# Query and key rows kept in DRAM as they are read, and loaded in four pieces by group of heads

### Which function is being tuned?

```python
NL, D, H, DFF = (6, 128, 16, 512)
HD = D // H
...
for i in range(NL):
    xn = _adaln(x, noise_emb, n1_w[i], n1_b[i])
    qkv = xn @ qkv_w[i].T
    q, k, v = jnp.split(qkv, 3, axis=-1)
    q = _rope(q.reshape(B, L, H, HD))
    k = _rope(k.reshape(B, L, H, HD))
    v = v.reshape(B, L, H, HD)
    a = _attn(q, k, v, src_mask).reshape(B, L, D) @ so_w[i].T
    x = x + a
    xn = _adaln(x, noise_emb, n2_w[i], n2_b[i])
    q = _rope((xn @ cq_w[i].T).reshape(B, L, H, HD))
    k = _rope((context @ ck_w[i].T).reshape(B, LC, H, HD))
    v = (context @ cv_w[i].T).reshape(B, LC, H, HD)
    a = _attn(q, k, v, ctx_mask).reshape(B, L, D) @ co_w[i].T
    x = x + a
    xn = _adaln(x, noise_emb, n3_w[i], n3_b[i])
    h = jax.nn.gelu(xn @ f1_w[i].T + f1_b[i], approximate=False)
    x = x + (h @ f2_w[i].T + f2_b[i])
```

### Which lines change?

- The scratch tensors in DRAM have the shape of the rows: unit (half of the partitions), row, pair of heads, token. The columns of the query and key weights and of the tables of angles are permuted to suit (`features`), and a store of all 128 partitions becomes two of 64.
- The mask row of the keys and the three rows beside it (and four unused) lie in the scratch of the keys, written once ahead of the layers, and come with every load: 56 rows in place of 48, and no load of the mask on its own.
- `load_rows` takes the place of `load_queries` and `load_keys`: four pieces for a visit, two pairs of heads each, four transfers each. A run in DRAM is 2 KB where it was 1 KB. Piece k waits for group k's scores of two visits ago, and from the third on for the piece two before it; the score matmuls of a group wait for its piece alone. The first piece waits for all stores of the visit.
- All tables of places are new (only some lines of them are shown).

```diff
+ROWS_STORED = 56
...
-            sp.dma_start(a["neg_mask"], m.negmask[:]).then_inc(neg_out, 16)
             sp.dma_start(a["neg_cmask"], m.negcmask[:]).then_inc(neg_out, 16)
-            sp.wait_ge(neg_out, 32)
+            for u in range(2):
+                for first, last in ((ROW_MASK, ROW_SHIFT), (ROWS_ALL, ROWS_STORED)):
+                    sp.dma_start(a["keys"][:, u, first:last].rearrange("b r i n -> b (r i) n"),
+                                 m.negmask[:].unsqueeze(1).to_broadcast([B, (last - first) * PAIRS, S])).then_inc(shift_out, 16)
+                for b in range(B):
+                    sp.dma_start(a["keys"][b, u, ROW_SHIFT:ROWS_ALL], m.shift_rows[:]).then_inc(shift_out, 16)
+            sp.wait_ge(neg_out, 16)
             for u in range(2):
                 shift, mask = u * ROW_BLOCK + ROW_SHIFT, u * ROW_BLOCK + ROW_MASK
-                for i in range(2):
-                    sp.dma_start(m.k6[shift:shift + 3, i], m.shift_rows[:]).then_inc(shift_out, 16)
                 for b in range(B):
                     sp.dma_start(m.kc6[shift:shift + 3, b, :, 0:N_CTX], m.shift_rows[:, :, 0:N_CTX]).then_inc(shift_out, 16)
                     sp.dma_start(m.kc6[mask:mask + 1, b, :, 0:N_CTX],
                                  a["neg_cmask"][b:b + 1, :].unsqueeze(1).to_broadcast([1, PAIRS, N_CTX])).then_inc(shift_out, 16)
-            sp.wait_ge(shift_out, 2 * 16 * (2 + 2 * B))
+            sp.wait_ge(shift_out, 16 * (2 * (2 + B) + 2 * 2 * B))
...
 def store_query_parts(sp, dst, parts, stored):
 
-    sp.dma_start(dst[:, 0:3, :], parts[:, 0:3, :]).then_inc(stored, 16)
-    sp.dma_start(dst[:, 3:5, :], parts[:, 0:2, :]).then_inc(stored, 16)
-    sp.dma_start(dst[:, 5:6, :], parts[:, 0:1, :]).then_inc(stored, 16)
+    for lo, hi in ((0, 3), (3, 5), (5, 6)):
+        for u in range(2):
+            sp.dma_start(planes(dst[u], lo, hi), parts[u * ROW_BLOCK:(u + 1) * ROW_BLOCK, 0:hi - lo, :]).then_inc(stored, 16)
 
 
 def store_key_part(sp, dst, parts, stage, stored):
 
     lo, hi = ((0, 3), (3, 5), (5, 6))[stage]
-    sp.dma_start(dst[:, lo:hi, :], parts[:, stage:stage + 1, :].to_broadcast([P, hi - lo, parts.shape[2]])).then_inc(stored, 16)
+    for u in range(2):
+        part = parts[u * ROW_BLOCK:(u + 1) * ROW_BLOCK, stage:stage + 1, :]
+        sp.dma_start(planes(dst[u], lo, hi), part.to_broadcast([ROW_BLOCK, hi - lo, parts.shape[2]])).then_inc(stored, 16)
+
+
+def planes(rows, lo, hi):
+
+    return rows[lo * HD:hi * HD].rearrange("(c r) i n -> (r i) c n", r=HD)
+
+
+def features():
+
+    halves, pairs = HD // 2, PAIRS
+    lane = np.arange(D)
+    u, low, high, i = lane // ROW_BLOCK, lane // (2 * pairs) % halves, lane // pairs % 2, lane % pairs
+    return (2 * i + u) * HD + high * halves + low
 
 
 VISITS = LAYERS * B
-OTHER_HALF = [lane ^ (HD // 2) for lane in range(32)]
+OTHER_HALF = [lane ^ PAIRS for lane in range(32)]
+PIECES = 4
+PIECE = PAIRS // PIECES
...
+STORED = 16 * 6
...
-        "second key", "third key", "store query", "store key 0", "store key 1", "store key 2", "load queries", "load keys", "values",
-        "copy values", "weights next", "gain next"),
+        "second key", "third key", "store query", "store key 0", "store key 1", "store key 2", "load rows", "values", "copy values",
+        "weights next", "gain next"),
...
-    "SP store key 0": (-53255,),
-    "SP store key 1": (-46993,),
-    "SP store key 2": (-40284,),
-    "SP store query": (-43955,),
-    "SP load queries": (-32643,),
-    "SP load keys": (-32960,),
+    "SP rows": (-5254, 15884, 28595, 49304),
+    "SP store key 0": (-48600,),
+    "SP store key 1": (-45658,),
+    "SP store key 2": (-45169,),
+    "SP store query": (-39894,),
+    "SP load rows": (-37813, -33135, -27137, -10113),
...
-    q_loaded, k_loaded, m_rows = [sems(n, range(2)) for n in ("queries_loaded", "keys_loaded", "shift_rows")]
+    def piece_landed(j):
+        return 64 * ((PIECES + 1) // 2 * (j // PIECES // 2) + j % PIECES // 2 + 1)
+
+    def rows_landed(sp, v):
+        for k in range(min(PIECES, 2)):
+            sp.wait_ge(loaded[v % 2][k], 64 * ((PIECES + 1) // 2) * (v // 2 + 1))
+
+    m_rows = sems("shift_rows", range(2))
+    loaded = [sems(f"rows_loaded{i}_", range(min(PIECES, 2))) for i in range(2)]
...
-            def load_queries(v):
-                b, i = v % B, v % 2
+            def load_rows(j):
+                v, k, b, i = j // PIECES, j % PIECES, j // PIECES % B, j // PIECES % 2
+                if k == 0:
+                    sp.wait_ge(x_stored["query"], STORED * (v + 1))
+                    sp.wait_ge(x_stored["key"], STORED * (v + 1))
                 if v >= 2:
-                    sp.wait_ge(scores["self"], PER_VISIT * (v - 1))
+                    sp.wait_ge(scores["self"], PER_VISIT * (v - 2) + PER_VISIT // PIECES * (k + 1))
+                if k >= 2:
+                    sp.wait_ge(loaded[i][k % 2], piece_landed(j - 2))
+                lo, hi = k * PIECE, (k + 1) * PIECE
                 for u in range(2):
-                    lo = u * ROW_BLOCK
-                    sp.dma_start(m.k6[lo + ROW_MASK:lo + ROW_SHIFT, i],
-                                 a["neg_mask"][b:b + 1, :].unsqueeze(1).to_broadcast([1, PAIRS, S])).then_inc(k_loaded[i], 16)
-                sp.wait_ge(x_stored["query"], 48 * (v + 1))
-                src = a["queries"][b].rearrange("(i u r) c n -> u (r c) i n", u=2, r=HD)
-                for u in range(2):
-                    sp.dma_start(m.q6[u * ROW_BLOCK:u * ROW_BLOCK + ROW_MASK, i], src[u]).then_inc(q_loaded[i], 16)
-
-            def load_keys(v):
-                b, i = v % B, v % 2
-                sp.wait_ge(x_stored["key"], 48 * (v + 1))
-                if v >= 2:
-                    sp.wait_ge(scores["self"], PER_VISIT * (v - 1))
-                src = a["keys"][b].rearrange("(i u r) c n -> u (r c) i n", u=2, r=HD)
-                for u in range(2):
-                    sp.dma_start(m.k6[u * ROW_BLOCK:u * ROW_BLOCK + ROW_MASK, i], src[u]).then_inc(k_loaded[i], 16)
+                    at = u * ROW_BLOCK
+                    sp.dma_start(m.k6[at:at + ROWS_STORED, i, lo:hi].rearrange("p i n -> p (i n)"),
+                                 a["keys"][b, u, :, lo:hi].rearrange("p i n -> p (i n)")).then_inc(loaded[i][k % 2], 16)
+                    sp.dma_start(m.q6[at:at + ROW_MASK, i, lo:hi].rearrange("p i n -> p (i n)"),
+                                 a["queries"][b, u, :, lo:hi].rearrange("p i n -> p (i n)")).then_inc(loaded[i][k % 2], 16)
...
             def load_cross(v):
-                sp.wait_ge(x_stored["cross"], 48 * (v + 1))
+                sp.wait_ge(x_stored["cross"], STORED * (v + 1))
                 if v:
                     sp.wait_ge(scores["cross"], PAIRS * v)
-                src = a["cross_queries"][v % B].rearrange("(i u r) c n -> u (r c) i n", u=2, r=HD)
                 for u in range(2):
-                    sp.dma_start(m.cq[u * ROW_BLOCK:u * ROW_BLOCK + ROW_MASK], src[u]).then_inc(c_loaded, 16)
+                    sp.dma_start(m.cq[u * ROW_BLOCK:u * ROW_BLOCK + ROW_MASK].rearrange("p i n -> p (i n)"),
+                                 a["cross_queries"][v % B, u].rearrange("p i n -> p (i n)")).then_inc(c_loaded, 16)
 
             def load_context(n):
-                sp.wait_ge(x_stored["context"], 48 * (n + 1))
+                sp.wait_ge(x_stored["context"], STORED * (n + 1))
                 if n:
                     sp.wait_ge(scores["cross"], PAIRS * B * n)
-                src = a["ctx_keys"].rearrange("(i u r) c (b n) -> u b (r c) i n", u=2, r=HD, b=B)
                 for b in range(B):
                     for u in range(2):
-                        sp.dma_start(m.kc6[u * ROW_BLOCK:u * ROW_BLOCK + ROW_MASK, b, :, 0:N_CTX], src[u, b]).then_inc(kc_loaded, 16)
+                        sp.dma_start(m.kc6[u * ROW_BLOCK:u * ROW_BLOCK + ROW_MASK, b, :, 0:N_CTX],
+                                     a["ctx_keys"][u, :, :, b * N_CTX:(b + 1) * N_CTX]).then_inc(kc_loaded, 16)
...
-                if i % PER_VISIT == 0:
-                    pe.wait_ge(q_loaded[v % 2], 32 * (v // 2 + 1))
-                    pe.wait_ge(k_loaded[v % 2], 64 * (v // 2 + 1))
+                if i % (PER_VISIT // PIECES) == 0:
+                    j = i // (PER_VISIT // PIECES)
+                    pe.wait_ge(loaded[v % 2][j % PIECES % 2], piece_landed(j))
...
+    turned = features()
...
-    cos, sin = rotary_tables()
+    cos, sin = (table[turned] for table in rotary_tables())
...
-SCRATCH = {"sent": ((SLOTS + TOP_K * T * P, D), F32), "answers": ((SLOTS, D), F32), "neg_mask": ((B, S), BF16), "neg_cmask": ((B, N_CTX), BF16), "queries": ((B, P, PRODUCTS, S), BF16),
-           "keys": ((B, P, PRODUCTS, S), BF16), "cross_queries": ((B, P, PRODUCTS, S), BF16), "ctx_keys": ((P, PRODUCTS, NC_ALL), BF16)}
+SCRATCH = {"sent": ((SLOTS + TOP_K * T * P, D), F32), "answers": ((SLOTS, D), F32), "neg_cmask": ((B, N_CTX), BF16), "queries": ((B, 2, ROW_MASK, PAIRS, S), BF16),
```

(258 more changed lines are left out.)

7 lines of the change are left out of this document (removed), and 12 rows, old and new, of the table OFFSETS.

### Where does the old version spend its time?

How to read it: one execution, slowest core, us unless ns; L and a number is a source line. 1 busy time by engine, 2 the same in 40 slices (tenths; PEclk the granted TensorE clock), 3 DMA queues, 4 the chain that set the end, 5 groups by cost and what they waited for, 6 DMA issues and landing times.

```text
span 2211.2 us, 40093 instructions
## 1 busy us (share of the span) xinstructions
PE 1802.6 (82%) x13138; PEld 767.3 (35%) x13138; DVE 1723.1 (78%) x4125; ACT 1517.0 (69%) x2808; POOL 1035.1 (47%) x1506
## 2 busy tenths in 40 slices
PE   4564185278999999999999999999999999999662
PEld 2332174122333333333333333333333333333231
DVE  6766111588899888998888987889988889888777
ACT  2443031156888888888888887888888888889553
POOL 2443712824454555454554554554545545444532
PEclk9766598569999999999999999999999999999785
DMA  3001122322423343423533325333244232432100
GB/s 101 1 0 38 56 86 76 85 52 69 96 66 67 88 101 79 92 59 70 108 82 83 79 55 112 86 68 88 53 106 94 71 81 68 90 86 59 30 2 20
DMA packets 153736, 155.11 MB, mean 70 GB/s; under 512 B 32247, under 2 KB 137523, under 8 KB 153523
## 3 DMA queue, kind: packets, MB, share of 16 engines
q1 hardware_dynamic: 151487, 148.34, 28.8%
q0 software_dynamic: 2048, 4.20, 0.7%
HBM read 82.15 MB, written 67.85 MB: 68 GB/s over the span
## 4 chain that ended last, share of the span: by engine, by line
PE 55%; DVE 10%; DMA 9%; POOL 6%; ACT 5%; issue 3%; SPq 2%; POOLq 0%; DVEq 0%; ACTq 0%
PE ps L1357 14%; DMA q<-scratch_queries 8%; PE ps L1310 7%; PE ps L1321 6%; DVE smax L1878 4%; PE ps L1459 4%; PE ps L1469 4%; ACT big L1586 4%; PE ps L1368 3%; PE ps L1433 2%; PE ps L600 2%; PE ps L610 2%; PE ps L1393 2%; PE ps L1344 2%; PE ps L1332 1%
## 5 line engine op out<-in xcount | busy, mean ns | idle before, releaser
L1586 ACT ACTIVATE big<-ps 128x512 f32<-128x512 f32 x1920 | 1009.6, 613 | 214.9 <-PE ps L1321 204.6
L1878 DVE TENSOR_REDUCE smax<-ps 128x1 f32<-128x512 f32 x1536 | 966.7, 684 | 175.8 <-PE ps L1310 123.3
L1357 PE MATMUL ps<-big,vaug 128*32 128x512 f32 x3072 | 430.4, 634 | 2.3 <-ACT xnT L1594 1.2
L1310 PE MATMUL ps<-k,q 49*128 49x512 bf16 x1536 | 294.7, 394 | 80.9 <-DMA q<-scratch_queries 56.1
L1321 PE MATMUL ps<-q,k 52*128 52x512 bf16 x1536 | 291.1, 392 | 9.2 <-DVE smax L1878 3.3
L1310 PEld LDWEIGHTS ps<-k,q 49*128 49x128 bf16 x1536 | 76.1, 94 | 314.4 <-DVE smax L1878 153.1
L1789 POOL CAST mparts<-smax 128x16 bf16<-128x16 f32 x96 | 19.2, 200 | 324.4 <-DVE smax L1878 324.4
L1886 DVE TENSOR_REDUCE maxima<-ps 128x4 f32<-128x308 f32 x384 | 157.2, 469 | 9.4 <-PE ps L1344 5.9
L1321 PEld LDWEIGHTS ps<-q,k 52*128 52x128 bf16 x1536 | 78.9, 94 | 215.5 <-issue 65.4
L1775 POOL TENSOR_TENSOR rot<-rot,cs 128x512 f32<-128x512 f32 x72 | 92.0, 1277 | 103.3 <-DVE rot L1897 103.3
L1780 POOL TENSOR_TENSOR hat<-rot,rparts 128x512 f32<-128x512 f32 x72 | 82.6, 1161 | 70.6 <-ACT rparts L1634 70.6
(11 more groups left out here) (312 smaller groups left out, 2938.2 us busy)
## 6 DMA issues: line engine op xcount, KB each, us to landing
k<-scratch_keys SPq DMA_DIRECT2D x48, 384.0 KB
q<-scratch_queries SPq DMA_DIRECT2D x48, 384.0 KB, 8.1
cq<-scratch_cross_queries SPq DMA_DIRECT2D x48, 384.0 KB, 6.0
scratch_keys<-rparts SPq DMA_DIRECT2D x24, 384.0 KB, 2.5
scratch_queries<-rparts SPq DMA_DIRECT2D x24, 384.0 KB
scratch_cross_queries<-rparts SPq DMA_DIRECT2D x24, 384.0 KB
scratch_keys<-rparts SPq DMA_DIRECT2D x24, 256.0 KB, 2.2
scratch_queries<-rparts SPq DMA_DIRECT2D x24, 256.0 KB
```

The lines of the kernel that those rows point to most:

```text
L1310: last = nc.tensor.matmul(out[u], m.q6[rows, v % 2, 2 * g + pr, qt * P:(qt + 1) * P], m.k6[rows, v % 2, 2 * g + pr, :], start=True, stop=True)
L1357: last = nc.tensor.matmul(m.ps[32 * j:32 * j + 32, pv_bank, :], of_head(m.vaug, v % 2 * TB + kt, g, j), of_quad("self", q)[:, j, :], start ...
L1586: nc.scalar.activation(of_quad(kind, p // 2)[:, p % 2 * 2 + u, :], bank("exp" if kind == "self" else "cross exp", p, u), ACT.Exp, scale=sc ...
L1878: nc.vector.tensor_reduce(m.smax[:, n % 2, qt, u, pr:pr + 1], bank("max", i, u), AX.X, ALU.max).then_inc(s_read["self"], 1)
```

### What were the times without the change?

| | |
|---|---|
| measured, median of 3 | 2217.02 us |
| the profiled execution's own time | 2213.04 us |
| its span | 2211.2 us |
| PE busy | 1802.6 us, 82% |
| DVE busy | 1723.1 us, 78% |
| ACT busy | 1517.0 us, 69% |
| POOL busy | 1035.1 us, 47% |
| DMA queue of the loads and stores | 151487 packets, 148.34 MB, 28.8% |

### What happened to the run time?

Change in run time: -3.1%.

| | before | after |
|---|---|---|
| measured, median | 2214.86 us | 2144.43 us |
| ratio after to before | | 0.9688, 95% interval 0.9665 to 0.9711 |
| span of the profiled execution | 2211.2 us | 2145.0 us |
| first score matmul | 438.4 us | 440.1 us |
| last use of the self-attention's values begins | 2055.9 us | 1986.4 us |

The layers take 1546.3 us (1986.4 less 440.1) where they took 1617.5 us (2055.9 less 438.4): 71.2 us less. The beginning is 1.7 us longer and the end 3.3 us (158.6 us after that last start, against 155.3). So the whole difference lies in the layers, and the new order of the beginning and the end gave nothing.

What follows compares the result with a forecast made beforehand. TensorE sets the pace in the layers, busy 246.6 of 256 us. A wait of 2.7 us less 1 us for stores, in 23 visits, gives 39 us: 2178 us forecast, between 2150 and 2216 us.

Steps and rivals of the forecast that it cites:

- The place of the gain: First score matmul of a visit: its wait for the load of the queries, 2.7 us a visit, would be covered.
- The sum: Over the layers: 2.7 us of wait less 1 us for the stores, in 23 visits, is 39 us gained.
- The deduction for the stores: SyncE issues 18 stores a visit in place of 9, 16 loads in place of 6: 1 us added for the last store.
- the estimate of 4 to 5 us for the first piece: Load before a visit's first score matmul: a quarter of the rows in longer runs, 3 to 4 us less than 8.1.
- Release by group: Loads in the layers: waiting for the exponentials of a group alone gains nothing, as those of two visits ago are over.
- VectorE as the next limit: In the layers: more than the 39 us can't come easily, since VectorE has 29 us of slack in 256.
- The order of the beginning and the end: Outside the layers' steady part: the new order may move the time 10 us either way.

### Why the gain was right in kind and too small in size

The forecast was 2178 us, between 2150 and 2216 us; the kernel took 2144.43 us against 2214.86 us, 70 us faster where 39 us were forecast. The main cause is that the first score matmul of a visit waits for a quarter of the query and key rows instead of all of them: with only the loads cut into four pieces, and layout, stores and order as before, the kernel took 2134.25 us against 2216.37 us, 82 us less, and TensorE's wait for that load was gone.

**The place of the gain, right.** The forecast put it at the first score matmul of a visit, 2.7 us of waiting for the load. The trace after has none of it, and 71.2 us of the difference lie in the layers.

**The sum, wrong: the clock was left out.** It counted 2.7 us a visit, the idle time alone, and put the clock that is lost behind it at nothing. The idle time was about as counted, 56.1 us in 21 waits. But around 15 of the 20 waits that came after 600 us the granted clock fell to its lower level for over 3 us (behind a pause of 2.23 us, to 0.51 and 0.64 in two stretches of 2 us: 1.7 us of work lost), 27.0 us of lost work in all. Waits and lost clock make 83 us; the four pieces alone, where both are gone, gained 82 us, and less the new layout's cost of some 10.7 us (below) it comes to 72 us, against 70 us for the whole change. I had the clock of 0.98 over the layers before me and took it for the pace of a busy engine; with the change it was 1.00.

Two other kernels agree. With the new order and the old code (2166.35 us) the waits were 22.2 us, the clock fell at two of 20 of them and lost 3.3 us. With all rows in one piece (2305.01 us) the waits were 114.7 us, the clock fell at all 20 after 600 us and lost 43.5 us behind them: 158 us together, against the 161 us by which this kernel was slower than the one with four pieces. Which waits cost clock isn't settled by their length: one of 1.61 us did, one of 2.72 us didn't.

**The deduction for the stores, right in kind and mis-sized.** The forecast took off 1 us a visit, 23 us in all, because SyncE issues twice the stores. At equal order of work the new layout with its stores cost some 10.7 us over the whole kernel (2145.0 against 2134.25 us, on two chips). It doesn't come as a wait for the first piece, which lands about 3 us before its use, but most likely as later cross queries and shift rows; that stays open, as no kernel changed the stores alone. Where the rows came in one piece and so had no such margin, the first load went out 3.9 us later behind the first store of the queries than in the old layout, and not 1 us.

**Runs of 2 KB, the estimate of 4 to 5 us for the first piece.** It took about 3.5 us. But the longer runs aren't the reason: a whole load took 11.8 us with runs of 8 KB and 11.6 us with runs of 1 KB, and four pieces in runs of 1 KB left no wait for the queries either. The amount is what shrank.

**Release by group, right.** The forecast said that waiting only for the own group's scores of two visits ago gives nothing. With the wait for all scores of that visit put back the kernel took 2143.61 us, against 2144.43 us.

**VectorE as the next limit, wrong.** The forecast held that more than 39 us can't come easily, since VectorE has only 29 us of slack in 256. It was busy 233.6 of 256 us after, and TensorE 253.1: TensorE's own work, now at full clock, is the limit.

**The order of the beginning and the end, within its 10 us.** They are 5 us longer together. With the new code the new order of everything is worth nothing (2145.0 us with the old tables, 2144.43 us with the new); with the old code it is worth 52 us, because it puts the load earlier against its use, and so takes most of the same wait (33.9 of 56.1 us) and of the clock's loss behind it. The two gains are one and the same, and don't add up.

### What carries over to other kernels?

When a large transfer stands ahead of the first use of its first bytes, cut it so that the first piece lands ahead of that use, and look for the cheapest cut: here halves gave 2150 us, quarters 2144 us, and the old layout cut in quarters 2134 us. Price a pause of a TensorE-bound loop with the clock behind it: read the granted clock in stretches of 2 us after the pause, and add what is lost there to the wait. And test the parts of a bundled change one by one; this one carried a new layout that cost some 10 us beside pieces that gave 82 us.

### What was unexpected of the hardware?

- A pause of 2.23 us was enough for the granted clock to fall to 0.51 and 0.64 in the stretches behind it, and it fell about 1.6 us after the work had gone on (in other visits between 0.4 us before that and 1.6 us after it). After a pause of 4.32 us it was 0.50 until 5 us after the pause. But behind a pause of 2.72 us it stayed at 1.00, and so it did behind one of 0.26 us.
- Loading 1.5 MB of rows from DRAM took 11.6 us from the first issue to the use in runs of 1 KB, and 1.6 MB took 11.8 us in runs of 8 KB.
- Six store issues of the queries held SyncE for 3.9 us, where three that moved as much had held it for 1.3 us (1110.50 to 1111.83).
